# Another order of the work between the gram chunks in units 0 and 3 of a DLRM tower kernel

### What does this kernel compute?

```python
e = jnp.stack([tbl_0[ids[:, 0]], ..., tbl_31[ids[:, 31]]], axis=1)   # 2048 x 32 x 64
gram = jnp.einsum('bnd,bmd->bnm', e, e)
rows, cols = jnp.triu_indices(32, k=1)
z = gram[:, rows, cols]                                              # 2048 x 496
h = jnp.concatenate([z, dense_ctx], axis=1)                          # 2048 x 512
h = jnp.maximum(h @ W_top1 + b_top1, 0.0)                            # 512 wide
h = jnp.maximum(h @ W_top2 + b_top2, 0.0)                            # 256 wide
y = h @ W_top3
```

### Which lines change?

In unit 0 the same halves of unit 1's pairs stand in other gaps: two halves now stand before chunks (0, 1) and (1, 1), one before each of the others, and one half more stands ahead of the last chunk. In unit 3 the first layer of unit 2 is issued in half blocks, of which the last two stand behind the chunks (0, 3) and (1, 0); the turns are split, two before chunk (0, 3) and one after it; the first output block of layer 2 is no longer split. The order of ACT's copies in unit 3 follows. DVE builds both halves of pair 5 before it copies unit 0's last gram. The POOL list that ties single gathers of unit 0 to gram chunks is shifted. No operation is added or removed.

```diff
 MOVES = 3 * Q
 
 NEAR_SPACERS, SPACERS = 1, 3
-NEAR_SPACED = range(48, 63)
-
-BEHIND = {48: (0, 0, 0), 50: (0, 0, 1), 52: (0, 0, 2), 54: (0, 0, 3),
-          57: (0, 1, 0), 59: (0, 1, 1), 61: (0, 1, 2), 63: (0, 1, 3),
+NEAR_SPACED = range(48, 64)
+
+BEHIND = {48: (0, 0, 0), 51: (0, 0, 1), 53: (0, 0, 2), 55: (0, 0, 3),
+          57: (0, 1, 0), 60: (0, 1, 1), 62: (0, 1, 2), 64: (0, 1, 3),
           87: (1, 0, 0), 89: (1, 0, 1), 91: (1, 0, 2), 93: (1, 0, 3),
           99: (1, 1, 0), 100: (1, 1, 1), 102: (1, 1, 2), 103: (1, 1, 3),
           137: (2, 0, 0), 139: (2, 0, 1), 141: (2, 0, 2), 143: (2, 0, 3),
@@ -402,18 +402,24 @@
                     act.wait_ge(w_in, 16 * 5)
                 else:
                     layer1(u - 1, 0)
+                    if u < LAST:
+                        layer1(u - 1, 1)
+                gram(u, 0, 0, (0, 1))
+                if u == LAST:
                     layer1(u - 1, 1)
-                gram(u, 0, 0, (0, 1))
                 if u > 0:
                     layer1(u - 1, 2)
-                    layer1(u - 1, 3)
-                if u == 0:
-                    for x in range(N_TURNS):
+                    if u < LAST:
+                        layer1(u - 1, 3)
+                if u == 0 or u == LAST:
+                    for x in range(N_TURNS if u == 0 else 2):
                         gathered(u, 1, x)
                 gram(u, 0, 1, (0, 1))
                 if u > 0:
-                    for x in range(N_TURNS):
+                    for x in range(0 if u < LAST else 2, N_TURNS):
                         gathered(u, 1, x)
+                if u == LAST:
+                    layer1(u - 1, 3)
                 gram(u, 1, 0, (0, 1) if u < LAST else (0,))
                 if u == LAST:
                     layer2(u - 1, (0,))
@@ -492,9 +498,9 @@
             for u in range(1, UNITS):
                 for g in range(N_PAIRS):
                     one_hots(u, g, 0)
+                    one_hots(u, g, 1)
                     if u == 1 and g == 5:
                         gram(0, 1, 1, (0, 1))
-                    one_hots(u, g, 1)
                     if u > 1 and g == 2:
                         gram(u - 1, 1, 1, (0, 1))
             for b in range(2):
@@ -604,23 +610,26 @@
                         turn(u, 0, g - N_PAIRS + N_TURNS)
                 if u == 0:
 
-                    for c in range(CHUNKS):
-                        if c == 2:
-                            turn(0, 1, 0)
-                            turn(0, 1, 1)
-                        if c == 3:
-                            turn(0, 1, 2)
-                        select(1, c // 2, (c % 2,))
-                        gram(0, 0, c)
-                    select(1, 2)
+                    select(1, 0, (0,))
+                    gram(0, 0, 0)
+                    select(1, 0, (1,))
+                    select(1, 1, (0,))
+                    gram(0, 0, 1)
+                    turn(0, 1, 0)
+                    turn(0, 1, 1)
+                    select(1, 1, (1,))
+                    gram(0, 0, 2)
+                    turn(0, 1, 2)
+                    select(1, 2, (0,))
+                    gram(0, 0, 3)
+                    select(1, 2, (1,))
                     gram(0, 1, 0)
-                    select(1, 3, (0,))
+                    select(1, 3)
                     gram(0, 1, 1)
-                    select(1, 3, (1,))
+                    select(1, 4, (0,))
                     gram(0, 1, 2)
-                    select(1, 4, (0,))
+                    select(1, 4, (1,))
                     gram(0, 1, 3)
-                    select(1, 4, (1,))
                     select(1, 5)
                     pe.wait_ge(w_in, 16 * 5)
                 elif u < LAST:
@@ -642,15 +651,25 @@
                     gram(u, 1, 3)
                     layer2(u - 1, 1, range(J1 // 2, J1))
                 else:
-                    for c in range(CHUNKS):
-                        layer1(u - 1, c)
-                        gram(u, 0, c)
-                    for x in range(N_TURNS):
+                    layer1(u - 1, 0, (0,))
+                    gram(u, 0, 0)
+                    layer1(u - 1, 0, (1,))
+                    layer1(u - 1, 1, (0,))
+                    gram(u, 0, 1)
+                    layer1(u - 1, 1, (1,))
+                    layer1(u - 1, 2, (0,))
+                    gram(u, 0, 2)
+                    layer1(u - 1, 2, (1,))
+                    for x in range(2):
                         turn(u, 1, x)
+                    gram(u, 0, 3)
+                    for x in range(2, N_TURNS):
+                        turn(u, 1, x)
+                    layer1(u - 1, 3, (0,))
                     gram(u, 1, 0)
-                    layer2(u - 1, 0, range(0, J1 // 2))
+                    layer1(u - 1, 3, (1,))
                     gram(u, 1, 1)
-                    layer2(u - 1, 0, range(J1 // 2, J1))
+                    layer2(u - 1, 0)
                     gram(u, 1, 2)
                     layer2(u - 1, 1, range(0, J1 // 2))
                     gram(u, 1, 3)
```

### What did one profiled run look like?

One profiled execution on the slowest core, in us unless ns is written; L12 is line 12 of the kernel. 1 busy time (PEld: TensorE's weight loads), 2 busy tenths in 40 slices (PEclk: granted clock), 3 DMA queues, 4 the chain that ended last, 5 costly groups with the idle time before them and its releaser, 6 DMA issues.

```text
span 416.7 us, 15183 instructions
## 1 busy us (share of the span) xinstructions
PE 376.1 (90%) x6576; PEld 214.2 (51%) x6576; DVE 229.8 (55%) x717; ACT 165.5 (40%) x264; POOL 276.0 (66%) x746
## 2 busy tenths in 40 slices
PE   0668787998989999999999999999999999989897
PEld 0334333455555554566455555565545555555586
DVE  2999999964647886007168887007258983000000
ACT  4346766622116935230354435230364425331222
POOL 6888888864447888655587898756488988610000
PEclk9999999999999999999999999999999999999999
DMA  5954751110103785101176821110077311015710
GB/s 169 381 144 139 255 175 43 44 43 17 19 17 62 152 217 194 23 16 19 19 140 153 236 69 47 23 21 17 14 132 151 74 20 24 19 19 95 148 49 0
DMA packets 38266, 37.51 MB, mean 90 GB/s; under 512 B 13804, under 2 KB 26936, under 8 KB 38072
## 3 DMA queue, kind: packets, MB, share of 16 engines
q1 hardware_dynamic: 29576, 28.54, 26.8%
q0 software_dynamic: 6144, 6.30, 7.4%
q10 hardware_dynamic: 2480, 1.71, 1.4%
HBM read 28.45 MB, written 8.09 MB: 88 GB/s over the span
## 4 chain that ended last, share of the span: by engine, by line
PE 75%; DVE 16%; ACT 3%; DMA 2%; issue 2%; ACTq 1%; DVEq 0%
PE sel_ps L523 38%; PE tower_ps L569 13%; DVE onehot L468 11%; PE gram_ps L554 10%; PE tower_ps L579 6%; PE gat_ps L539 3%; PE tower_ps L523 3%; PE gat_ps L523 3%; DVE tabs L456 2%; DVE work L451 2%; ACT vecs L334 2%; DMA ids_wide<-ids_scratch 1%; DMA ids_scratch<-sel_f 1%; DMA sel_ids<-in_ids_sel_dram 1%; ACTq L180 1%
## 5 line engine op out<-in xcount | busy, mean ns | idle before, releaser
L468 DVE TENSOR_SCALAR onehot<-ids_wide,row_ids 128x512 bf16<-128x512 f16 x688 | 201.2, 364 | 97.7 <-PE sel_ps L523 85.1
L297 POOL DMA_INDIRECT rows<-in_tbl_dram,gat_ids x192 | 195.4, 1018 | 71.4 <-PE gram_ps L554 52.3
L523 PE MATMUL sel_ps<-onehot,tabs 128*64 128x512 bf16 x1872 | 211.6, 382 | 29.7 <-DVE onehot L468 17.5
L523 PEld LDWEIGHTS sel_ps<-onehot,tabs 128*64 128x64 bf16 x1872 | 110.5, 110 | 124.5 <-issue 28.4
L334 ACT COPY vecs<-sel_ps 64x256 f32<-64x256 f32 x144 | 87.3, 606 | 91.8 <-PE sel_ps L523 73.3
L293 POOL MEMSET spare<- 128x1 f32 x546 | 80.5, 147 | 20.4
L569 PE MATMUL tower_ps<-work,w_sb 128*128 128x512 f32 (+1 forms) x160 | 58.7, 515 | 1.0 <-ACT h L357 1.0
L554 PEld LDWEIGHTS gram_ps<-vecs 64*32 64x32 f32 x4096 | 38.6, 105 | 26.6 <-issue 26.4
L554 PE MATMUL gram_ps<-vecs 64*32 64x32 f32 x4096 | 43.2, 201 | 5.9 <-issue 5.8
L569 PEld LDWEIGHTS tower_ps<-work,w_sb 128*128 128x128 f32 x160 | 29.2, 190 | 20.8 <-issue 17.2
L475 DVE COPY work<-gram_ps 128x512 f32<-128x512 f32 x8 | 5.2, 687 | 53.6 <-PE gram_ps L554 53.6
(11 more groups left out here) (19 smaller groups left out, 56.3 us busy)
## 6 DMA issues: line engine op xcount, KB each, us to landing
ids_wide<-ids_scratch SPq DMA_DIRECT2D x40, 256.0 KB, 5.7
rows<-in_tbl_dram,gat_ids POOLq DMA_INDIRECT x192, 2.5
products<-work SPq DMA_DIRECT2D x12, 248.0 KB
products<-work SPq DMA_DIRECT2D x24, 120.0 KB
work<-in_packed_dram SPq DMA_DIRECT2D x5, 512.0 KB, 5.4
work<-products SPq DMA_DIRECT2D x9, 256.0 KB
work<-in_packed_dram SPq DMA_DIRECT2D x3, 640.0 KB, 4.1
work<-in_packed_dram ACTq DMA_DIRECT2D x2, 512.0 KB, 5.0
```

What stands on the lines that cost most here:

```text
L297: nc.gpsimd.indirect_dma_start(out=rows[:, r, k, h, :], out_offset=None, in_=tables[GATHERED[k]], in_offset=bass.IndirectOffsetOnAxis(ap=g ...
L468: last = nc.vector.tensor_scalar(onehot[:, n % RING, c - c0, :], ids_wide[:, k, :], row_ids[chunks[k]][:, c:c + 1], None, ALU.is_equal)
L523: last[at] = nc.tensor.matmul(sel_bank(u, g)[DIM * at:DIM * at + DIM, :], tabs[:, first_chunk[k] + c, part, :], onehot[:, piece_no(u, g, h ...
```

### How long did it take before?

| what | before |
|---|---|
| median of 3 runs | 417.81 us (417.23 to 419.79) |
| profiled execution, own time | 418.46 us |
| its span | 416.7 us |
| PE busy | 376.1 us (90%) |
| POOL busy | 276.0 us (66%) |
| DVE busy | 229.8 us (55%) |
| ACT busy | 165.5 us (40%) |
| granted TensorE clock | 0.999 |
| chain that ended last | PE 75%, DVE 16%, ACT 3%, DMA 2%, issue 2% |
| PE's gram line L554 | 4096 matmuls, 43.2 us busy, 5.9 us idle before them, 5.8 of it "issue" |
| DMA queue of instructions q8 | 51 packets, 0.84 MB |

### What happened to the run time?

New time over old: 0.9871, so faster.

The changed kernel takes 413.11 us (median of 4 runs, 412.81 to 413.51); the kernel before took 418.59 us over the 4 runs counted beside it. The ratio of the two times is 0.9871, 95% interval 0.9834 to 0.9908. The profiled execution took 412.82 us with a span of 411.0 us, 5.7 us shorter than before.

The account below looks back on a forecast made before the run. The prediction took PE to bound the kernel in both places, so only its idle stretches could move: minus 1.36 us in unit 3 plus 0.9 in unit 0, or minus 0.5 us, gives 417.3 us, range 414.9 to 418.9.

Parts of the forecast that it names:

- PE bounds the kernel, and only its idle stretches can move: Units 0 and 3: PE bounds both places, no matmul is added or removed, so only PE's idle stretches can change the time.
- In unit 3 two waits go: Unit 3: waits of 0.64 us for ACT's turn copy and 0.72 us at round 1's first chunk become hidden, minus 1.36 us.
- the stops there bring nothing: Unit 3 gram chunks: two stops of some 0.65 us each replace three of about 0.43, so no gain.
- The two places that the prediction gave for stops in unit 3: Unit 3, after the gaps of 1.9 us: the new order leaves two stops, some 0.65 us each.
- There is a boundary every 256 instructions, and the block behind it needs about 3.7 us: PE's program: a boundary every 128 matmuls with their weight loads; the stretch behind it seems to need about 3.7 us.
- PE stops whenever 128 matmuls take less than that: Gram chunks: PE stops if 128 matmuls between boundaries take less than the about 3.7 us the next stretch needs.
- Unit 0 loses 0.9 us: Unit 0: stops of about 2.3 and 1.9 us plus small ones, 4.4 us against 3.5 before, plus 0.9 us.
- its fast side: Unit 0: the 5.3 us gaps let two stretches arrive, stops vanish, 413.5 us; faster by over 1% had chance 0.07.
- POOL's shifted gathers as the danger: Unit 0: POOL's shifted gathers slow instruction arrival, each of eight chunks stops a further 0.3 us, time 419.7 us.

### Why was the prediction wrong, and what the cause is?

The forecast was 417.3 us, and the kernel took 413.11. The main cause of the measured 5.5 us (418.59 to 413.11) is that PE no longer stops for instructions in unit 0. PE's program comes in blocks of 256 instructions. Each takes some 3.6 to 4.1 us from the moment PE's sequencer, which reads the program ahead of the execution, enters the block in front of it; this is an estimate from the packets of the instruction queue and the stops. Before, two blocks came 1.60 and 1.72 us late in unit 0. The new order moved the block boundaries against the work so that none comes late: PE's stretch from the first gram chunk to unit 1's dense layers shrank from 72.82 to 68.21 us. Of these 4.6 us the stops are 3.5 (with a third one of 0.17), a wait for DVE behind them that fell from 0.76 to 0.49 us is 0.3, and the rest is work that ran slower around the stops, such as 24 matmuls in 3.04 us instead of 2.78. With unit 0's part of the change alone the kernel took 414.92 us.

That it is the place of the boundaries, and not the order as such, is shown by 40 dummy matmuls put into PE's idle start, which are 160 instructions and so move every boundary by 160 against the work. The old order then took 416.40 us, 3.0 us less than without them and without the two stops in unit 0. The new order took 418.36 us, 5.3 us more than without them, with a stop of 1.72 us in another chunk. 64 dummy matmuls, which are exactly 256 instructions, changed neither kernel clear of noise (419.16 and 413.74 us) and left the stops of the old order at the same matmuls.

Point by point:

- **PE bounds the kernel, and only its idle stretches can move.** Right in the main. PE's busy time went from 376.1 to 375.7 us, the span by 5.7 us.
- **In unit 3 two waits go, of 0.64 us for ACT's copy of a turn and 0.72 us at the first chunk of round 1, minus 1.36 us; the stops there bring nothing.** The two waits went. The measured gain of unit 3, 1.1 us, is near the forecast by luck, since what the prediction left out nearly cancels. The stops inside chunks fell from 1.31 to 0.39 us in the profiled execution, and a later wait for ACT is 0.15 us shorter. Against that stand two new waits. One is 0.88 us at the first chunk, where only half a dense block is now in front of it and ACT copies the last selected pair and the last turn until 350.40 us; the other is 0.47 us for the products at the start of the last dense passes. The two places that the prediction gave for stops in unit 3 are right. It put them at 0.65 us each; they measured 0.14 and 0.25 us in this execution, 0.69 and 0.52 us with the old list of gathers, and 0.55 and 0.52 us with the 64 dummy matmuls.
- **There is a boundary every 256 instructions, and the block behind it needs about 3.7 us.** Right. All 29 stops inside gram chunks in the eight traces lie at the same count, 193 or 194 beyond a multiple of 256, and the fetch packets are of 16384 bytes, 3.4 us apart at the least.
- **PE stops whenever 128 matmuls take less than that. One boundary falls at the end of the double half (48 matmuls, 5.3 us) ahead of chunk (0, 1), the next at the end of that chunk, 1.3 us later: a stop of about 2.3 us, and one of 1.9 us at (1, 1) in the same way. Unit 0 loses 0.9 us.** This is the step that failed: unit 0 gained 4.6 us and has no stop. The boundaries do lie there by count, at the first matmul of chunk (0, 1) and just behind its last one. But the step took a fetch to be set off when PE *executes* its way to the boundary. In the trace after, the packet that belongs to the first of the two starts at 95.34 us, while the double half in front of it runs until 97.03 us. Packets start some 1.3 us after the sequencer has got to a boundary, so it was there nearly 3 us ahead of the execution. The block came at about 97.75 us (95.34, a packet of 1.01 and 1.4), ahead of the chunk's end at 98.25. At chunk (1, 1) the packet starts at 114.84 us, 1.3 us before PE executes the boundary, and the block came at about 117.2 us, before PE needed it at 117.91. The lead of 3 us is some 50 instructions in the double half, whose 96 take 5.3 us; inside a gram chunk, with 256 instructions in 1.22 us, as many would be a lead of under 0.3 us. Both are estimates from these rows, and the prediction had no term for such a lead. It named this outcome as its fast side, at 413.5 us, with too small a chance, 0.07.
- **POOL's shifted gathers as the danger.** Not seen. With the old list of gathers in the new order the kernel took 414.43 us, so if anything the shifted list helps.

What stays open is how far the sequencer can run ahead and what holds it, and whether the shifted list of gathers brings the last 0.6 us. Neither unit 3's part nor DVE's new order was run alone. Unit 3's 1.1 us is read from two traces, and the stretch of unit 3 took 64.38 to 65.42 us in three traces with the old order and 63.26 to 63.74 us in three with the new one.

### What carries over to other kernels?

Where an engine runs many tiny instructions, look for "issue" idle in the middle of a run of equal instructions, and count instructions between the stops: here they lay multiples of 256 instructions apart, so the supply of instructions was the limit, and the order of the work in unit 0 mattered mainly through where the block boundaries fell. In this kernel a boundary at the end of 5.3 us of long instructions cost nothing, since the next fetch started under them, at 95.34 us with the long instructions ending at 97.03. Such a gain is fragile: any edit that adds instructions ahead of the place moves the boundaries, so a change elsewhere can win or lose 3 to 5 us here without touching this code. Dummy instructions in an idle stretch are a cheap way to find that out; count them as the trace shows them, since 64 written ones were 256 here and moved nothing.

### What did the runs show of the hardware that was not expected?

- Over the 29 stops of the eight traces, PE went on 1.21 to 1.61 us after the awaited packet had ended, and the next packet started 1.0 to 1.6 us after PE went on in 24 of them, 1.9 to 2.4 us in five. A packet of 16384 bytes took 0.88 to 1.47 us.
- Only one block was ever under way for PE: the packets of the instruction queue never started less than 3.34 us apart and took at most 1.47 us. The Trainium skill, "Runtime: NRT & Kernel Launch", section "Instruction fetch mechanics", gives PE room for 2048 instructions; no run here shows PE living on such a reserve, since it stopped for a block whose packet had ended only 1.2 to 1.6 us before.
- A matmul written once on 64x32 f32 operands stands as two matmuls with two weight loads in the trace (64 written, 128 executed), so a gram chunk is 256 instructions for 64 written ones: a whole block in 1.22 us, three times as fast as blocks come.
- A stop's size varies from one execution to the next at the same matmul: 0.42, 0.41 and 0.48 us in unit 3 before, 0.86, 0.42 and 0.76 us with unit 0's part alone.
